# Four slots in flight instead of three in a gated delta-rule layer, with decay matrices built transposed

### What is the reference?

```python
mixed_qkv = _causal_conv_silu(hidden_states @ W_qkv, conv_w)      # 4 taps
z = hidden_states @ W_z
beta = sigmoid(hidden_states @ W_b)
g = -exp(A_log) * softplus(hidden_states @ W_a + dt_bias)
q = _l2norm(q) * DK ** (-0.5);  k = _l2norm(k)                    # each key head serves 2 value heads

def step(S, xs):
    q_t, k_t, v_t, g_t, b_t = xs
    S = S * exp(g_t)
    kv = einsum('bhk,bhkv->bhv', k_t, S)
    S = S + einsum('bhk,bhv->bhkv', k_t, (v_t - kv) * b_t)
    return (S, einsum('bhk,bhkv->bhv', q_t, S))
...
o = o * rsqrt(mean(o * o) + EPS) * norm_w * silu(z)
h = h + o @ W_out
h = h + ffn(layernorm(h))        # shared expert, and routed experts where the weight truncates to 1
```

### What does the change do?

- A slot of the stream now holds the solve of n, the levels of n+1, the block inversion of n+2 and the front of n+3. The levels have PSUM banks 2 and 3 to themselves, the solve banks 0 and 1. xt and L have four buffers (one for each p), o has two.
- The decay matrix is summed transposed (the mask `above` as weights, g spread over `upto`). So L and P come out of VectorE transposed and side by side in one tile mp. The transposes of l_ and p_ are gone, and so are l_, p_, lt, pt, l14 and lc. The pair products of a key head are one instruction for k by k and k by q.
- beta times the squared reciprocal of k's norm is now a scale on L's rows, spread over the mask by ScalarE (bm) and multiplied into the decays (eb). The right sides are v times irk.
- The blocks go to lanes by DMA patterns alone: L is stored as whole rows of 98, read as 14x14 blocks (transposed in the reading on GpSimd), and both inverses are stored as blocks and read as rows into xn and xt, from an area whose rest is zeroed once. The spreading by ScalarE (xn) and GpSimd (xt) is gone.
- The gate z is projected with channels on the partitions, and multiplied in after the transposition of the output, by VectorE, in the same instruction that reads it from PSUM.
- The residual h goes to memory and comes back by DMA, as a copy of it was made by VectorE before.

```diff
 def decay_sums(b, p, c):
-    pe.matmul(bank[4][0:C, 0:QH * C], upto_all, gs[:, c], start=True, stop=True
+    pe.matmul(bank[4][0:C, 0:QH * C], above_all, gs[:, c], start=True, stop=True
-def turn_squares(b, p, c):
-    for h_ in range(QH):
-        mm = pe.transpose(bank[4][0:C, h_ * C:(h_ + 1) * C], l_[:, h_, :], eye)
-    mm.then_inc(sem["lt_psum"], 1)
-    for h_ in range(QH):
-        mm = pe.transpose(bank[5][0:C, h_ * C:(h_ + 1) * C], p_[:, h_, :], eye)
-    mm.then_inc(sem["pt_psum"], 1)
 def project_z(b, p, c):
-        mm = pe.matmul(bank[6][0:C, c * QH * DH:(c + 1) * QH * DH], hT[:, k, c * C:(c + 1) * C],
-                       w_z[:, k, p * QH * DH:(p + 1) * QH * DH], start=(k == 0), stop=(k == KD - 1))
+        mm = pe.matmul(bank[6][:, c * T:(c + 1) * T], w_z[:, k, tile * 128:(tile + 1) * 128],
+                       hT[:, k, :], start=(k == 0), stop=(k == KD - 1))
...
-    for h_ in range(QH):
-        V.scalar_tensor_tensor(l_[:, h_, :], bank[5 + h_ // 2][0:C, 0:C], b2[:, c, h_:h_ + 1],
-                               e_[:, c, h_, :], ALU.mult, ALU.mult).then_inc(sem["l_part"], 1)
+    V.tensor_tensor(eb[:], e_[:, c], bm[:, c], ALU.mult).then_inc(sem["eb_ready"], 1)
+def coupled(b, p, c):
     for kk in range(2):
-        V.tensor_tensor(p_[:, 2 * kk:2 * kk + 2, :], over(bank[5 + kk][0:C, C:2 * C], 2, 1),
-                        e_[:, c, 2 * kk:2 * kk + 2, :], ALU.mult).then_inc(sem["p_part"], 1)
+        V.tensor_tensor(mp[:, p, c, hs],
+                        over(bank[5 + kk][0:C, 2 * C * c:2 * C * (c + 1)].rearrange("p (r n) -> p r n", r=2), 2, 1),
+                        over(eb[:, hs], 2, 2), ALU.mult).then_inc(sem["mp_ready"], 1)
-def gather_blocks(b, p, c):
-    V.tensor_reduce(lc[:, QH * c:QH * (c + 1)], l14[:, c].rearrange("p h (q j) -> p h j q", q=NB),
-                    AX.X, ALU.add).then_inc(sem["lc_ready"], 1)
-def read_pt(b, p, c):
-    V.tensor_tensor(pt[:, p, c], quad(bank[5], C), over(upto, QH, 1), ALU.mult
+def read_ogT(b, p):
+    V.tensor_tensor(ogT[:, p], bank[7][:, 0:2 * T].rearrange("p (r n) -> p r n", r=2), zs[:, p], ALU.mult
...
     # TensorE's slot, after (a = n+3, i = n+2, n = n+1, t_ = n-1 of the slot that is solved)
+    solve_1(b, p, 0)
+    project(*a, 0)
+    turn_v(*i)
+    solve_2(b, p, 0)
+    project(*a, 1)
+    solve_3(b, p, 0)
+    level_y(*n, 0, 0); level_y(*n, 0, 1)
+    project_z(*a, 0)
+    state(b, p)
+    level_x(*n, 0, 0)
+    output(b, p, 0)
+    level_x(*n, 0, 1)
+    project_z(*a, 1)
+    carry(b, p)
+    sums(*a)
+    turn_out(*t_)
+    turn_x(*n, 0); turn_x(*n, 1)
+    solve_1(b, p, 1)
+    level_y(*n, 1, 0); level_y(*n, 1, 1)
+    turn_k(*a)
+    solve_2(b, p, 1)
+    decay_sums(*a, 0)
+    pairs(*a)
+    solve_3(b, p, 1)
+    level_x(*n, 1, 0)
+    decay_sums(*a, 1)
+    level_x(*n, 1, 1)
+    output(b, p, 1)
...
     # VectorE's slot, after
+    mean_squares(*t_)
+    convolve(*a, 0)
+    right_sides(*i)
+    solved(b, p, 0)
+    to_state(b, p)
+    silu(*a, 0)
+    read_y(*n, 0, 0); read_y(*n, 0, 1)
+    gated(*t_)
+    update_x(*n, 0, 0); update_x(*n, 0, 1)
+    read_ogT(*t_)
+    carried(b, p)
+    convolve(*a, 1)
+    silu_z(*a)
+    read_y(*n, 1, 0); read_y(*n, 1, 1)
+    silu(*a, 1)
+    scales(*a)
+    solved(b, p, 1)
+    decayed(*a, 0)
+    coupled(*a, 0)
+    update_x(*n, 1, 0); update_x(*n, 1, 1)
+    output_1(b, p)
+    decayed(*a, 1)
+    coupled(*a, 1)
```

More of the change, by code:

```diff
@@ L79, in masks @@
     row, col = i[:, None], i[None, :]
[L80 to L82 removed]
+    keep = [row <= col, row > col, row == col]
     for s in LEVELS:
@@ L205, in build @@
         gam = sb("gam", [C, NP, 2, NC, QH])
-        b2g = sb("b2g", [C, NP, QH])
-        ktok = rows("ktok", [NP, NC, 2 * DH])
+        b2s = sb("b2s", [C, NP, QH])
+        irk = sb("irk", [C, NC, QH])
+        ktok = rows("ktok", [NP, 2 * DH])
         rv = rows("rv", [NP, NC, QH, DH])
[L209 to L216, removed]
+        mp = rows("mp", [NP, NC, QH, 2, C])
+        lanes = sb("lanes", [NB * NA, BK, BK])
+        inv = sb("inv", [NB * NA, 2, BK, BK])
+        inv_tmp = sb("inv_tmp", [NB * NA, BK * BK])
         xn = rows("xn", [2, NC, QH, C])
-        xt = rows("xt", [2, NC, QH, C])
+        xt = rows("xt", [NP, NC, QH, C])
         y = rows("y", [NC, QH, C])
@@ L282, in images, with ahead, behind @@
             epilogue()
[L284 to L290, removed]
+        def ahead(b, p, more, n):
+            return (b + (p + n) // NP, (p + n) % NP) if p + n < NP or more else None
+        def behind(b, p, tail):
+            return (b, p - 1) if p else (b - 1, NP - 1) if tail else None
         def is_first(b, p):
@@ L301, in to_lanes @@
             def to_lanes(b, p):
[L303 to L306, removed]
+                for c in range(NC):
+                    sp.wait_ge(sem["mp_ready"], value(b, "mp_ready", 2 * nth(p, c)))
+                    sp.dma_start(by_row(t["blocks"], 0, c, 1), mp[:, p, c, :, 1, :]).then_inc(sem["blocks_out"], 16)
@@ L314, in from_lanes @@
-                sp.dma_start(xc[:].rearrange("p a r j -> p a (r j)"), shuffled(t["inverses"], 2 * BK, by_lane=False)
-                             ).then_inc(sem["inv_back"], 16)
+                for r in range(2):
+                    sp.dma_start(by_lane(t["inverses"], r), inv[:, r]).then_inc(sem["inv_out"], 16)
+                if not (isinstance(b, int) and b == 0 and p < 2):
+                    sp.wait_ge(sem["y_psum"], value(b, "y_psum", 4 * (p - 1)) if p > 1 else
+                               value(b - 1, "y_psum", 4 * (NP + p - 1)))
@@ new lines, in from_lanes, with keep_h @@
+                sp.wait_ge(sem["inv_out"], value(b, "inv_out", 32 * (p + 1)))
+                for r, dst in enumerate((xn[:, p % 2], xt[:, p])):
+                    sp.dma_start(dst.rearrange("p c h n -> p (c h) n"), by_row(t["inverses"], r, 0, NC)
+                                 ).then_inc(sem[f"inv_back_{p % 2}"], 16)
+            def keep_h(b):
+                sp.wait_ge(sem["h_ready"], value(b, "h_ready"))
+                sp.dma_start(t["h"][bass.ds(b, 1)].rearrange("a p c d -> p (a c) d"), h_new[:]
+                             ).then_inc(sem["h_stored"], 16)
@@ L325, in prologue @@
                 load_x(0)
+                sp.wait_ge(sem["zeroed"], 1)
+                for k in range(2 * NA):
+                    sp.dma_start(bass.AP(tensor=t["inverses"].tensor, offset=k * PLANE, ap=[[ROW, C + 1], [1, ROW]]),
+                                 full["mp"][0:C + 1].rearrange("p a c h r n -> p (a c h r n)")[:, 0:ROW]
+                                 ).then_inc(sem["inv_zeroed"], 16)
+                sp.wait_ge(sem["inv_zeroed"], 32 * NA * 1)
                 for dst, src in loads:
@@ L333, in prologue @@
                 to_lanes(0, 1)
+                from_lanes(0, 1)
+                to_lanes(0, 2)
             def slot(b, p, tail, more):
[L336 to L339, removed]
+                a, i = ahead(b, p, more, 3), ahead(b, p, more, 2)
+                if p == 0 and tail:
+                    bring_h(b - 1)
+                if p == 0 and more == 2:
                     sp.wait_ge(sem["embedded"], value(b + 1, "embedded"))
                     load_x(b + 2)
+                if p == 0 and more:
+                    keep_h(b + 1)
+                if i:
+                    from_lanes(*i)
                 if a:
                     to_lanes(*a)
-                if p == 0 and tail:
+                if p == 1 and tail:
                     store(b - 1)
             def epilogue():
+                bring_h(NI - 1)
                 store(NI - 1)
@@ L556, in solve_2 @@
                 pe.wait_ge(sem["u1_ready"], value(b, "u1_ready", nth(p, c)))
-                four(bank[2 * c], lambda h_: lt[0:TOP, p, c, h_, :], lambda h_: u1[0:TOP, c, h_, :], DH
+                if c == 0 and not is_first(b, p):
+                    pe.wait_ge(sem["o1_ready"], before(b, p, "o1_ready", 1))
+                four(bank[0], lambda h_: mp[0:TOP, p, c, h_, 1, :], lambda h_: u1[0:TOP, c, h_, :], DH
                      ).then_inc(sem["w_psum"], 1)
@@ L642, in front_alone @@
                 turn_k(b, p)
-                for c in range(NC):
-                    decay_sums(b, p, c)
-                    pairs(b, p, c)
-                    turn_squares(b, p, c)
-                turn_v(b, p)
+                decay_sums(b, p, 0)
+                pairs(b, p)
+                decay_sums(b, p, 1)
+                if p < 2:
+                    turn_v(b, p)
             def prologue():
@@ L654, in prologue @@
                 gates(0)
-                front_alone(0, 0)
-                front_alone(0, 1)
-            def slot(b, p, tail, more):
-                a = front_of(b, p, more)
-                is_tail, is_head = p == 0 and tail, p == 1 and more
-                level_y(b, p, 0, 0)
+                for p in range(3):
+                    front_alone(0, p)
+                for lv in range(NL):
+                    for c in range(NC):
+                        if lv:
```

(134 more changed lines are left out.)

520 lines of the change are left out of this document (219 added, 301 removed).

### What does the profiler show before the change?

The page is one execution under the profiler, slowest core; times in us unless marked ns, Lnnn a source line. Parts: engine busy times, 40 slices in busy tenths (PEclk is TensorE's granted clock), DMA queues, the critical chain, the costliest instruction groups (busy, mean ns, idle before and its releaser), DMA issues.

```text
span 8522.9 us, 196620 instructions
## 1 busy us (share of the span) xinstructions
PE 7813.3 (92%) x64514; PEld 6704.7 (79%) x64514; DVE 5979.0 (70%) x17885; ACT 3952.8 (46%) x10882; POOL 4105.5 (48%) x8964
## 2 busy tenths in 40 slices
PE   6999999999999999999999999999999999999998
PEld 5777877778777787877787778777777777787777
DVE  5777667676777776767767777677676776776765
ACT  3444444444444444444444444444444444444443
POOL 3454544444444544545444445444454544444543
PEclk8999989999999999999999999999999999999998
DMA  1111111011111110111111101111111111111110
GB/s 44 20 15 20 17 18 20 15 20 17 19 19 18 19 20 15 20 17 18 20 17 18 20 15 20 17 18 20 15 20 20 15 21 17 18 20 16 20 17 12
DMA packets 948121, 159.32 MB, mean 19 GB/s; under 512 B 918869, under 2 KB 931958, under 8 KB 946776
## 3 DMA queue, kind: packets, MB, share of 16 engines
q1 hardware_dynamic: 947160, 146.25, 10.4%
HBM read 82.57 MB, written 63.62 MB: 17 GB/s over the span
## 4 chain that ended last, share of the span: by engine, by line
PE 69%; DVE 18%; issue 7%; DMA 4%; ACT 2%; DVEq 0%; POOL 0%; SPq 0%; ACTq 0%; POOLq 0%
PE bank L509 27%; PE bank L426 7%; PE bank L609 5%; PE bank L435 5%; PE bank L479 5%; PE bank L393 4%; DVE yc L1264 2%; DVE l_ L1318 2%; PE bank L543 2%; DMA inverses<-inv 2%; PE bank L492 2%; DMA xc<-inverses 2%; PE bank L499 2%; ACT xn L851 1%; DVE y L1340 1%
## 5 line engine op out<-in xcount | busy, mean ns | idle before, releaser
L1040 POOL TENSOR_TENSOR l<-l_,mask 98x392 f32<-98x392 f32 x512 | 485.4, 948 | 1750.5 <-DVE l_ L1318 1750.5
L509 PE MATMUL bank<-xn,lt 128*98 128x98 f32 x8192 | 936.4, 259 | 220.0 <-issue 182.7
L1264 DVE SCALAR_TENSOR_TENSOR yc<-bank,conv_w,yc 128x193 f32<-128x193 f32 (+2 forms) x3072 | 1089.2, 409 | 23.6 <-ACT yc L785 23.6
L509 PEld LDWEIGHTS bank<-xn,lt 128*98 128x98 f32 x8192 | 885.3, 175 | 253.7 <-issue 190.8
L1340 DVE TENSOR_TENSOR y<-bank,mask 98x392 f32<-98x392 f32 x1024 | 575.3, 562 | 584.9 <-PE bank L509 584.4
L1057 POOL TENSOR_TENSOR inv_tmp<-lanes,inv 63x12 f32<-63x12 f32 (+5 forms) x3072 | 868.2, 283 | 220.7
L1060 POOL TENSOR_TENSOR inv<-inv,inv_tmp 63x12 f32<-63x12 f32 (+5 forms) x3072 | 813.2, 265 | 240.8
L426 PE MATMUL bank<-hT,w_qkv 128*128 128x196 f32 x4096 | 872.5, 361 | 0.0
L785 ACT ACTIVATE yc<-bank,conv_w 128x196 f32<-128x196 f32 x1024 | 377.9, 420 | 932.3 <-PE bank L426 930.8
L867 ACT ACTIVATE w_<-bank,small_c 98x256 f32<-98x256 f32 x512 | 242.5, 474 | 1169.5 <-PE bank L509 1169.5
L426 PEld LDWEIGHTS bank<-hT,w_qkv 128*128 128x128 f32 x4096 | 749.6, 210 | 0.0
(11 more groups left out here) (172 smaller groups left out, 18638.4 us busy)
## 6 DMA issues: line engine op xcount, KB each, us to landing
xT<-in_x SPq DMA_DIRECT2D x64, 588.0 KB, 3.8
inverses<-inv SPq DMA_DIRECT2D x256, 96.5 KB
xc<-inverses SPq DMA_DIRECT2D x256, 96.5 KB
out<-out_t SPq DMA_DIRECT2D x64, 196.0 KB
h_kept<-h SPq DMA_DIRECT2D x64, 196.0 KB
blocks<-lc SPq DMA_DIRECT2D x256, 48.2 KB
lanes<-blocks SPq DMA_DIRECT2D x256, 48.2 KB
w_qkv<-in_w_qkv SPq DMA_DIRECT2D x1, 2048.0 KB
```

Source lines behind the costliest of these rows:

```text
L509: mm = pe.matmul(into[0:C, h_ * w:(h_ + 1) * w], lhsT(h_), rhs(h_), start=True, stop=True)
L1040: nc.gpsimd.tensor_tensor(l14[:, c], l_[:], over(mask[:, LOWER, :], QH, 1), ALU.mult).then_inc(sem["l14_ready"], 1)
L1264: V.scalar_tensor_tensor(yc[:, tile, late:], bank[4 + half][:, r * T:(r + 1) * T - late], w, yc[:, tile, late:], ALU.mult, ALU.add).then_i ...
```

### What were the times without the change?

| | before |
|---|---|
| median of 3 runs | 8513.17 us |
| profiled execution | 8524.7 us |
| its span | 8522.9 us |
| TensorE matmul busy | 7813.3 us (92%) |
| VectorE busy | 5979.0 us (70%) |
| GpSimd busy | 4105.5 us (48%) |
| ScalarE busy | 3952.8 us (46%) |
| mean granted TensorE clock | 0.942 |
| DMA queue of the transfers, share of 16 engines | 10.4% |
| chain that ended last | PE 69%, DVE 18%, issue 7%, DMA 4%, ACT 2% |

### What happened to the run time?

New time over old: 0.9132, so faster.

The changed kernel takes 7771.17 us (median of 4 runs, 7753.14 to 7788.51). The kernel before takes 8512.49 us. The ratio is 0.9132, with a 95% interval of 0.9109 to 0.9155. The mean clock of the changed kernel's four executions was 0.954 to 0.960; the profiled one has 0.960.

What follows compares the result with a forecast made beforehand. The prediction took TensorE to bound the kernel nearly everywhere, busy for 7813 us, 92% of the span. Busy time of 7160 us plus idle time of 550 us gave 7710 us, between 7440 and 8080.

Steps and rivals of the forecast that it cites:

- Busy time down by 650 us, to 7160: On TensorE: without the transposes of the squares and with a cheaper gate projection, busy time falls by 650 us to about 7160.
- the gate projection: On TensorE: 527 us becomes 436 by taking the form of the q/k/v projection, 90 us less.
- I count nothing for them: Pair products on TensorE: same columns in half as many instructions, with no saving counted.
- The transposes, 559 us of busy time: On TensorE: the transposes of the squares l_ and p_, 286 and 273 us, leave its work.
- The 183 us of idle time "where the inverses come back": TensorE's wait at a slot's first level product, put down to inverses returning from DMA; most of it should go.
- 1 us in each slot for the carried part, 250 us: VectorE holds up TensorE once a slot, the carried part coming behind the reading of the output's transpose; 250 us allowed.
- Idle time of 550 us: TensorE's idle time, 710 us before, comes to about 550 us, after waits removed, the carried part and longer pipeline filling.
- VectorE stays below TensorE, at 5500 us: VectorE loses squares, block collecting and masking, gains products and the gate; estimated 5500 us, still below TensorE.
- The rival, that VectorE's order makes TensorE wait 5 us more in each slot: VectorE's fixed order of reads for three slots costs 1280 us, giving 8900 us; slower by over 0.2% had chance 0.06.

### Why was the prediction right, and where it was not?

The forecast of 7710 us, between 7440 and 8080, held the measured 7771 us. The main cause of the gain is the work taken from TensorE, as predicted: its busy time fell by 737 of the 772 us by which the profiled span fell. Putting such work back into TensorE's stream, with the four-slot order left in place, gave 8329.11 us against 8509.3 for the kernel before: 76% of the gain was gone again. The deeper pipeline, with that work in place, gained the other 24% at most, and TensorE's idle time went only from 709.6 to 674.6 us. But it was not idle weight either. With three quarters of the transposes taken out of the kernel before, in its three-slot order, the time rose by 2.4%. What the change took away paid in the new order, and not in the old one. That the sum came so near is in part luck, as its terms missed both ways:

- **Busy time down by 650 us, to 7160.** It fell by 737, to 7077. The 650 are 559 for the transposes and 90 for the gate projection, sums and differences of rows of the profile. The row of the gate projection was right to the microsecond or so (436 forecast, 436.7 measured), but rows overlap where one group runs into the next, and together they make 9114.7 us where TensorE was busy for 7813.3. With each record counted only up to the start of the next, the transposes were 450 us and the gate projection fell by 42, 492 and not 650. What made up for it was not in the sum. One term was put at nothing without a reason: the pair products, "I count nothing for them", fell by 84 us (314 to 230). The same columns in half as many instructions are not the same time: with two instructions for each put back, in one run and with k alone as weights, they took 268 us. The rest is mostly the clock, below.
- **The transposes, 559 us of busy time.** Sixteen transposes of a constant in a slot, put back into the changed kernel, were busy for 443 us and cost 387 us. The 559 were two rows that overlap, 494 us with both counted once. Why 494 us became 443 was not tried apart. And taken out of the kernel before alone, three quarters of them made it slower, by 2.4%: TensorE's idle time rose to 865 us, and its granted clock fell from 0.942 to 0.905. Their removal pays in the new order; it was not a sum that could be taken off in any order.
- **The 183 us of idle time "where the inverses come back"**, which were to go. This step failed. The wait without a releaser came 61 times, once for each return to the start of the instruction loop, which has 62 turns, and fell on the level product only because that stood first in the loop's body. After the change it stands at the embedding, with 142.4 us. With two images in each turn it came 30 times, with 77.7 us. The Trainium skill ("Runtime: NRT & Kernel Launch", section "Instruction fetch mechanics") says that a taken branch to a target outside of the fetched pages stalls the engine until these are brought; the halving with the number of turns agrees.
- **1 us in each slot for the carried part, 250 us.** TensorE was to wait this long where VectorE computes rv, the carried part of the solve. Measured: 0.94 us, 240.3 us in all. The place and the size were right, its price was not: with the carried part exchanged with the reading of the output's transpose, on VectorE, which itself waited 579.3 us for TensorE in all slots, the kernel took 7276.09 us, by the ratios 471 us less than the change. Half of that is idle time (248 us), half is busy time (240 us), for the same 58114 records: TensorE's busy time at the lower clock fell from 575 to 162 us.
- **Idle time of 550 us.** It was 675. The waits for y, yc, us, l_ and xn (349 us) went as hoped, but those for rv and u (331 us) took their place, and the turn of the loop stayed. The 125 us too little here and the 83 us too much of busy time partly cancel: the total is off by 41 us against the profiled span, and by 61 against the median.
- **VectorE stays below TensorE, at 5500 us.** It was 5460, 70% of the span. The rival, that VectorE's order makes TensorE wait 5 us more in each slot, did not come: the waits for rv and u are 331 us together, 1.3 us in each slot.
- **What was left out: the clock.** The mean granted clock was 0.942 before and 0.960 after. The span times the clock is 8029 and 7441 us. An estimate by that: 588 us of the 772 are work and waits, and some 184 are what less time at the lower level gave. Nearly all of that is in the busy time, where 925 us were at the lower level before and 575 after. The forecast priced rows of before at before's clock, so it held a small part of this without saying so.

### What carries over to other kernels?

Where one engine is busy for 92% of the span, the gain of a change is first read from that engine's rows, but rows whose records overlap overstate it when they are added (transposes of 559 us by two rows, 450 us of the busy time, 387 us when put back). A wait of TensorE can have a second price in what runs after it: here the exchange that took away a wait of 0.94 us in each slot was worth 471 us and not 240. And work taken away can cost time: without three quarters of its transposes the old order had more idle time, a lower clock, and took 2.4% longer. Two parts of a change, less work and a new order, can each gain little or nothing alone and pay together. A wait with no releaser is first to be counted: if it comes once for each turn of the loop, and half as often with half as many turns, it belongs to the loop, not to the instruction that stands behind it.

### What did the runs show of the hardware?

TensorE's granted clock has two levels, 1.00 and 0.50 in the rows (values between are means of a stretch), and in these traces falls to the lower after stretches in which the engine is partly idle. In the changed kernel, at the turn of the loop (busy of 2 us, then the other engines, the granted clock, DMA share, GB/s):

```profile
4058.00:4060.00 2.00, 1.06 (x13) 0.93 (x11) 2.00 (x6) 1.30 (x5) 0.00 (x0) 1.00 0.56 123
4060.00:4062.00 2.00, 0.98 (x3) 0.79 (x4) 1.48 (x3) 0.63 (x1) 0.00 (x0) 0.82 1.09 277
4062.00:4064.00 2.00, 2.00 (x6) 1.29 (x6) 0.00 (x0) 0.00 (x0) 0.00 (x0) 0.50 0.37 80
4064.00:4066.00 2.00, 2.00 (x9) 1.44 (x8) 0.85 (x2) 0.00 (x0) 0.77 (x2) 0.82 0.07 8
```

With the carried part ahead of the reading of the output's transpose, TensorE has as little work at the turn shown here (0.42 + 1.61 us of 4, against 1.06 + 0.98), and keeps its clock:

```profile
4036.00:4038.00 2.00, 0.42 (x5) 0.29 (x4) 1.90 (x6) 1.25 (x4) 0.00 (x0) 1.00 0.93 235
4038.00:4040.00 2.00, 1.61 (x8) 1.26 (x9) 0.94 (x2) 0.05 (x1) 0.00 (x0) 1.00 0.66 163
```

So one such stretch does not always bring the clock down. A short wait can: the changed kernel's wait for rv is 0.94 us in the mean and 1.9 at most, and 1185 of the 4080 records of the first level product right behind it started at the lower level, 60 with 1280 unread transposes put ahead of the wait, and none with the wait gone. That product took 909.4, 816.2 and 809.4 us. Over the whole kernel the mean clock was 0.960, 0.971 and 0.986. The Trainium skill ("TensorE: Matmul & The Clock Gate", section "HAM oscillation — how this bites in real kernels") describes a kernel whose waits for DMA throttle the engine again and again, so that each new burst of work starts at half rate; the counts and stretches above agree, with the waits for VectorE and for the loop in the place of DMA. Why two images in each turn, with 75 us less idle time, had a lower mean clock (0.949) than one (0.960) stays open; the two were not run side by side.
